# Adjacency tested against zero in SBUF by VectorE, transposed masks moved from PSUM by ScalarE

## The edit

VectorE compares the whole adjacency block with zero in SBUF, in place, in one instruction (`test`); TensorE's turns wait for it in place of the load. The halves of the turned masks are moved from PSUM to `maskT` by ScalarE as copies. The test of block s + 2 stands at the end of VectorE's pass s; ScalarE's moves of block s + 1 stand behind its `weight_high` and ahead of its normalisation of block s - 1.

```diff
@@ -225,6 +225,7 @@
         s_scat = [sem(f"s_scat{i}") for i in range(2 * G)]
         s_tr = [sem("s_trA"), sem("s_trB")]
         s_mask = [sem("s_maskA"), sem("s_maskB")]
+        s_test = sem("s_test")
         s_agg, s_deg, s_rdeg, s_pre, s_x1, s_ln, s_ve, s_pow, s_nmr, s_h = (
             sem(n) for n in ("s_agg", "s_deg", "s_rdeg", "s_pre", "s_x1", "s_ln", "s_ve", "s_pow", "s_nmr", "s_h"))
         s_ht, s_htc, s_lg, s_lgc = (sem(n) for n in ("s_ht", "s_htc", "s_lg", "s_lgc"))
@@ -528,12 +529,20 @@
                 act.activation(half_of(hi, w, half), half_of(raw_w(w), w, half), ACT.Copy,
                                scale=w_scale[:, w:w + 1].bitcast(F32)).then_inc(s_whi, 2 if half is None else 1)
 
+            def mask(s, half):
+                u = s % 2
+                act.wait_ge(s_tr[half], s + 1)
+                wait(act, s_agg, s - 1)
+                act.activation(maskT[:, u, HJ * half:HJ * (half + 1)], mask_ps[half], ACT.Copy).then_inc(s_mask[half], 1)
+
             def turned(t):
                 act.wait_ge(s_xT, t + 1)
                 wait(act, s_z, t - 1)
                 act.activation(xT[:, t % 2], xT_ps[t % 2], ACT.Copy).then_inc(s_xTc, 1)
 
             turned(0)
+            for half in range(2):
+                mask(0, half)
             for t in range(NT):
                 if t + 1 < NT:
                     turned(t + 1)
@@ -544,11 +553,15 @@
                     weight_high(k - 1, q)
                 if q >= 2:
                     weight_norm(k, q - 2)
+                if t == 7 or t == 11:
+                    mask(1, t // 11)
 
             for s in range(LAST + 1):
                 c, r = s - 1, s - 2
                 if s + EARLY < NT:
                     weight_high(s + EARLY)
+                if 2 <= s + 1 < NT:
+                    mask(s + 1, 0)
                 if 0 <= r < NT:
                     act.wait_ge(s_ht, r + 1)
                     wait(act, s_lg, r)
@@ -569,6 +582,8 @@
                     act.wait_ge(s_nmr, c + 1)
                     wait(act, s_hlo, c - 1)
                     wait(act, s_ht, c - 1)
+                    if 2 <= s + 1 < NT:
+                        mask(s + 1, 1)
                     act.activation(h32[:, o], x1[:, o], ACT.Identity, bias=nmr2[:, o:o + 1], scale=rs2[:, o:o + 1]).then_inc(s_h, 1)
 
             act.wait_ge(s_param, 1)
@@ -590,12 +605,11 @@
 
         @block.vector
         def _(dve):
-            def mask(s, half):
+            def test(s):
+
                 u = s % 2
-                wait(dve, s_tr[half], s + 1)
-                wait(dve, s_agg, s - 1)
-                dve.tensor_scalar(maskT[:, u, HJ * half:HJ * (half + 1)], mask_ps[half], 0.0, None,
-                                  ALU.is_gt).then_inc(s_mask[half], 1)
+                dve.wait_ge(s_adj[u], 16 * (s // 2 + 1))
+                dve.tensor_scalar(adj_rows[:, u], adj_rows[:, u], 0.0, None, ALU.is_gt).then_inc(s_test, 1)
 
             def products_split():
 
@@ -652,6 +666,7 @@
             bias_columns()
             row_stats(0)
             row_stats(1)
+            test(0)
             normalise(0)
             low(0)
             dve.wait_ge(s_setP, 3)
@@ -663,8 +678,6 @@
             normalise(1)
             row_stats(2)
             products_split()
-            mask(0, 0)
-            mask(0, 1)
             low(1)
             products_low()
             normalise(2)
@@ -716,10 +729,8 @@
                     if q == 3:
                         low_part(k - 1, 2)
                         low_part(k - 1, 3)
-                if t == 7:
-                    mask(1, 0)
-                if t == 11:
-                    mask(1, 1)
+                if t == 3:
+                    test(1)
 
             def finish_rows(c):
 
@@ -815,13 +826,8 @@
                     weight_scale(low)
                 if 0 <= c < NT:
                     finish_rows(c)
-                if 2 <= s + 1 < NT:
-                    mask(s + 1, 0)
                 if low is not None:
                     low_part(low, 0)
-                if 2 <= s + 1 < NT:
-                    mask(s + 1, 1)
-                if low is not None:
                     low_part(low, 1)
                 if 0 <= r < NT:
                     logits(r)
@@ -834,6 +840,8 @@
                 if low is not None:
                     low_part(low, 2)
                     low_part(low, 3)
+                if s + 2 < NT:
+                    test(s + 2)
 
             n = 0
 
@@ -969,7 +977,7 @@
         def _(pe):
             def transpose_rows(s, half):
                 u = s % 2
-                wait(pe, s_adj[u], 16 * (s // 2 + 1))
+                wait(pe, s_test, s + 1)
                 wait(pe, s_mask[half], s)
                 for j in range(HJ):
                     at = (half * HJ + j) * P
```

## The computation

```python
mask = (adj > 0).astype(x.dtype)
deg = jnp.sum(mask, axis=1, keepdims=True)
agg = mask @ x / jnp.maximum(deg, 1.0)
self_f = x @ W_self + b_self
nb_f = agg @ W_nb + b_nb
out = relu(concatenate([self_f, nb_f], -1) @ W_comb + b_comb)
...
gate_probs = softmax(x @ gate_w + gate_b)
top_v, top_i = top_k(gate_probs, 2); top_w = softmax(top_v)
for e in range(8):
    ce = sum(where(top_i == e, top_w, 0.0), -1)
    h = relu(x @ w1[e] + b1[e])
    out = out + ce[..., None] * (h @ w2[e] + b2[e])
```

## Where the time went without the edit

| | before |
|---|---|
| median of 3 runs | 488.61 us |
| profiled execution | 485.47 us, its span 483.7 us |
| TensorE busy over the span | 364.1 us (75%) |
| VectorE busy | 324.0 us (67%) |
| ScalarE busy | 223.4 us (46%) |
| GpSimd busy | 159.8 us (33%) |
| busy from 86 to 110 us, of 24: TensorE, VectorE, ScalarE | 20.20, 21.13, 15.59 us |
| busy from 130 to 157 us, of 27: TensorE, VectorE, ScalarE | 19.77, 22.22, 15.54 us |
| DMA share from 86 to 110 us, from 130 to 157 us | 0.97, 0.85 |
| mean granted clock of TensorE | 0.910 |

### One profiled run, no edit

How to read it: one execution, slowest core, us unless ns; L and a number is a source line. 1 busy time by engine, 2 the same in 40 slices (tenths; PEclk the granted TensorE clock), 3 DMA queues, 4 the chain that set the end, 5 groups by cost and what they waited for, 6 DMA issues and landing times.

```text
span 483.7 us, 12861 instructions
## 1 busy us (share of the span) xinstructions
PE 364.1 (75%) x3778; PEld 284.5 (59%) x3779; DVE 324.0 (67%) x949; ACT 223.4 (46%) x473; POOL 159.8 (33%) x202
## 2 busy tenths in 40 slices
PE   1717885988676798202998999989999989999980
PEld 1603543867575687101766777667777767677750
DVE  1694667889996998480466676657666657766761
ACT  1226787665672742200444444444444435445540
POOL 3120000332464564850022332233333233333332
PEclk9957997989797989755899999999999999999996
DMA  7993020999797862544334444444444434545410
GB/s 180 342 375 63 0 45 11 218 305 225 193 254 257 192 168 75 168 144 152 122 78 124 131 132 119 130 130 127 130 126 130 122 111 106 146 120 143 124 18 0
DMA packets 41092, 69.40 MB, mean 143 GB/s; under 512 B 5028, under 2 KB 30824, under 8 KB 40936
## 3 DMA queue, kind: packets, MB, share of 16 engines
q1 hardware_dynamic: 31608, 52.19, 31.8%
q0 software_dynamic: 9456, 16.86, 19.4%
HBM read 45.22 MB, written 12.67 MB: 120 GB/s over the span
## 4 chain that ended last, share of the span: by engine, by line
PE 27%; DVE 22%; DMA 19%; issue 12%; ACT 6%; SPq 5%; DVEq 3%; POOL 2%; ACTq 1%; POOLq 0%
DMA out_dram<-XL,dst_now 8%; PE bank L1143 5%; DMA XH<-W1S 4%; PE bank L1132 3%; DMA W1S<-in_L_ffn_w_dram 3%; PE bank L1134 3%; PE bank L1133 3%; DVEq L924 3%; PE bank L1144 2%; DVE W1S L687 2%; ACT w_stage L585 2%; DMA w_stage<-in_x_dram 2%; DVE w_stage L954 2%; PE bank L989 2%; PE bank L988 2%
## 5 line engine op out<-in xcount | busy, mean ns | idle before, releaser
L585 ACT ACTIVATE w_stage<-bank,biasA,scaleA 128x128 f32<-128x128 f32 x312 | 117.5, 456 | 145.1 <-PE bank L1134 145.1
L1132 PE MATMUL bank<-maskT,XH 128*128 128x128 f16 x624 | 122.7, 221 | 10.1 <-issue 5.6
L1143 PE MATMUL bank<-W2S,w_stage 128*128 x312 | 118.2, 380 | 11.8 <-DVE w_stage L956 11.2
L1133 PE MATMUL bank<-maskT,XH 128*128 128x128 f16 x624 | 122.5, 221 | 0.0
L1134 PE MATMUL bank<-maskT,W1S 128*128 128x128 f16 x624 | 122.3, 221 | 0.0
L473 POOL DMA_INDIRECT out_dram<-XL,dst_now x39 | 63.2, 1621 | 171.4 <-DVE XL L941 104.4
L1132 PEld LDWEIGHTS bank<-maskT,XH 128*128 128x128 f16 x624 | 61.8, 99 | 46.4 <-issue 13.9
L1144 PE MATMUL bank<-W2S,w_stage 128*128 x312 | 85.0, 272 | 0.0
L988 PE MATMUL bank<-XH,maskT 128*128 128x257 f16 x256 | 64.9, 292 | 1.8 <-DVE maskT L597 1.1
L989 PE MATMUL bank<-XL,maskT 128*128 128x256 f16 x256 | 64.8, 291 | 0.0
L1133 PEld LDWEIGHTS bank<-maskT,XH 128*128 128x128 f16 x624 | 61.8, 99 | 2.8
(11 more groups left out here) (196 smaller groups left out, 610.5 us busy)
## 6 DMA issues: line engine op xcount, KB each, us to landing
XH<-W1S SPq DMA_DIRECT2D x39, 512.0 KB, 3.2
adj_rows<-in_adj_dram POOLq DMA_DIRECT2D x16, 512.0 KB, 6.0
W2S<-in_L_ffn_w_dram SPq DMA_DIRECT2D x8, 1024.0 KB, 8.5
W1S<-in_L_ffn_w_dram SPq DMA_DIRECT2D x7, 1024.0 KB, 10.4
maskT<-hslots SPq DMA_DIRECT2D x39, 130.0 KB, 2.1
w_stage<-in_x_dram SPq DMA_DIRECT2D x4, 512.0 KB, 9.8
x<-in_x_dram SPq DMA_DIRECT2D x16, 128.0 KB, 3.9
out_dram<-x SPq DMA_DIRECT2D x16, 128.0 KB, 2.4
```

The lines of the kernel that those rows point to most:

```text
L585: ins = act.activation(act32[:, c], src, ACT.Relu, scale=scaleA[:, bass.ds(e, 1)], bias=biasA[:, bass.ds(e, 1), c:c + 1].rearrange("p a c ...
L1132: pe.matmul(dst, hi, xgT[:, u, kd], start=(kd == 0), stop=False)
L1133: pe.matmul(dst, hi, xgT[:, u, KD + kd], start=False, stop=False)
L1143: pe.matmul(bank[5 + u][:], hid_h[:, u, c], both, start=(c == 0), stop=False)
```

## Forecast, written ahead of the run

No engine is full; the order in which VectorE and TensorE release each other decides. Loop 15 us, routing 9 and projection 2, less about 10 hidden, gave plus 16 us: 505 us, range 490 to 522.

## Timing with the edit

The edit cost 4.8% of the run time.

The changed kernel takes 512.08 us (median of 4 runs, 509.84 to 514.63), against 488.43 us before: a ratio of 1.0481, with a 95% interval of 1.043 to 1.0532, or 23.7 us more.

What follows compares the result with a forecast made beforehand.

Steps and rivals of the forecast that it cites:

- The durations: VectorE's test from SBUF estimated at 0.7 us, half of the two old moves; ScalarE's moves at 1.0 us each.
- The loop: Passes after the projection: turns to last product 5.1 us, logits and pieces 1.6, test 0.7, handovers 0.2, so 7.6 us.
- about nine ordinary passes: Passes after the projection without routing: the closed loop costs 1.7 us more in each, 15 us in all.
- The hidden part: Waits for weight loads, already on the chain of waits, hide about 10 us of the added time.
- the charge for the three passes with routing: VectorE's pieces end 6 us after TensorE began its turns; 3 us charged for each pass, 9 us in all.
- ScalarE's 2 us in the projection: In the projection, the moves given to ScalarE were to cost 2 us.
- The other side: VectorE's work alone sets the 14 passes, TensorE has slack: 14 times 0.7 us off, 479 us; faster by over 1%: 0.10.

## Looking back

### Why the prediction was right in direction, and where its sum was off

The main cause is the place of the new test in VectorE's program: it stands last in the pass, behind the logits, which wait for TensorE, and TensorE's next pass waits for it. With the test moved ahead of the logits, and nothing else changed, the kernel took 489.89 us, where the change as made took 512.08 and the kernel before about 488.5. With the moves from PSUM alone given to ScalarE, and no test, it took 489.17 us; with the test alone at the end of the pass, and the moves left to VectorE, 514.59 us.

**The durations held.** The prediction put the test at 0.7 us, half of the two old moves, and ScalarE's moves at 1.0 us; they measured 0.685 and 1.013 us. The Trainium skill, "VectorE: DVE Perf Modes", in its section on the perf-mode tier table, gives 693 ns for such an instruction on 2048 bf16 values that lie in SBUF, in a mode four times as fast as the plain one, and at most the twofold mode where an operand is in PSUM. The trace agrees: 685 ns for 2048 values from SBUF, 687 ns for 1024 from PSUM.

**The loop was there.** The prediction saw that the test waits for the logits, the logits for TensorE's last product, and TensorE's next turns for the test, and put a pass at 7.6 us where it had been 5.94. From one logits to the next the changed kernel took 7.33 us at full clock (111.88 to 119.21 us) and 8.98 us where the clock was lower (102.90 to 111.88 us, granted 0.81). TensorE waited for the test 12 times, 33.3 us in all; the prediction had charged 24 us, 15 for about nine ordinary passes and 9 for three with routing.

**What lengthens the loop is the work between logits and test, more than the wait for the logits.** With the test moved ahead of the two weight pieces (1.4 us a pass) the kernel took 499.51 us; directly behind the logits, ahead of the routing too, 492.83 us; ahead of the logits 489.89 us. By the ratios, the pieces cost 13.3 us, routing and destinations 6.1 us, and the place behind the logits 2.9 us, each give or take about 3 us.

**The hidden part was near for the waits it named.** The prediction let 10 us vanish in waits for weight loads that were on the chain already. TensorE's waits for the weight norms fell by 9.0 us; with its waits for other work of ScalarE and for the old moves, 15.3 us went.

**The terms that were mis-sized.** The sum came to plus 16 us and the measurement to plus 23.7; the time lies in the range of 490 to 522 us, 7 us above the 505 that was forecast. The term with the largest error is the charge for the three passes with routing. The prediction took half of the 6 us by which VectorE's pieces ended after TensorE had begun its turns, 3 us a pass and 9 in all, because TensorE had later waited for the same work. TensorE waited 5.84, 5.65 and 5.47 us there, 17.0 in all:

```profile
125.97 1.03 PE L984 MATMUL bank<-ident_b,adj_rows 128*128 128x128 bf16 x8 [5.84 <-DVE adj_rows L612]
137.70 1.04 PE L984 MATMUL bank<-ident_b,adj_rows 128*128 128x128 bf16 x8 [3.56 <-DVE adj_rows L612]
```

The nine other waits come to 16.4 us, near the 15 charged, but unevenly: 3.56 us in each of the two passes behind a routing, where VectorE works out the destinations ahead of the test, and 0.3 to 2.4 us in the other seven.

One term was missing, TensorE's clock. From the first `pre` (which `finish_rows` writes once per block) to the last, its mean granted clock fell from 0.89 to 0.84, and it was busy 95.72 us for what had taken 88.99, 6.7 us more. The fall follows a wait: by slices of 2 us, the granted clock was at 0.79 from 122 to 124 us, in the wait of 5.84 us, and at 0.50, which is 1.2 GHz, from 124 to 130 us, though TensorE was busy throughout from 126 on; then it was at 1.00 again. The same matmul took 0.42 us at first and 0.27 us behind that:

```profile
126.80 0.42 PE L996 MATMUL bank<-XH,maskT 128*128 128x257 f16 x1
...
130.79 0.27 PE L996 MATMUL bank<-XH,maskT 128*128 128x257 f16 x1
```

The 6.7 us are no rate per wait. With the test ahead of the last two pieces TensorE waited 19.2 us for it and was busy 95.6 us in the same stretch; with the test ahead of the logits it did not wait for it at all and was busy 91.8 us, in an execution of 495.14 us. How much of the 6.7 us the waits bring stays open.

The three windows from one `pre` to the next from a routing on show how waits and clock follow on each other, before (length; TensorE's busy us with its count is next, the granted clock is the last but two):

```profile
111.00:122.05 11.05, 8.96 (x91) 7.76 (x89) 9.94 (x39) 5.42 (x9) 2.67 (x5) 1.00 0.93 222
122.05:130.35 8.30, 5.07 (x32) 4.21 (x33) 7.39 (x25) 4.97 (x7) 3.19 (x5) 0.59 0.71 200
130.35:136.76 6.41, 5.48 (x59) 5.00 (x58) 6.17 (x17) 4.96 (x7) 5.51 (x7) 1.00 0.78 226
```

and after:

```profile
114.58:126.53 11.95, 5.54 (x56) 4.99 (x54) 9.37 (x39) 7.29 (x11) 2.07 (x4) 0.86 0.61 166
126.53:138.25 11.72, 7.59 (x64) 6.25 (x62) 7.04 (x24) 6.61 (x8) 4.19 (x6) 0.79 0.65 170
138.25:148.45 10.20, 8.40 (x62) 6.86 (x61) 5.69 (x15) 7.16 (x9) 4.44 (x7) 0.73 0.70 194
```

Before, 91 matmul records of TensorE fall in the window with the routing, a pass ahead, and only 32 in the next. After, it did 56 in the window with the routing, waited 5.8 us for the test, and did the rest later, at a granted clock of 0.79 and then 0.73 (the clock has two levels, so these are shares of the time at 2.4 and at 1.2 GHz). So the window with the routing grew by only 0.9 us, and the two behind it by 3.4 and 3.8 us, 8.1 together, where the charges of the prediction come to 6.4 (3 for the routing and twice 1.7). The other wrong term is ScalarE's 2 us in the projection: the first `pre` came 0.4 us later.

The errors cancel in part, and that is luck: the waits for the test came out 9.3 us above their charge and the longer busy time of TensorE added 6.7, while 5.3 us more than charged were hidden and the projection cost 1.6 us less.

**The other side fell too.** If VectorE's work had set the passes, 10 us were to come off. In the kernel without the test VectorE was busy 16 us less over the span and the time was 1.0009 of before (0.9978 to 1.004). VectorE at 21 of 24 us was nearly full and still not what decided: TensorE's waits for the weight norms were there as before (15.7 us, 15.9 before).

### What to carry to other kernels

When work moves to another engine, or to an earlier step of a chain, look at its place in the program of an in-order engine before its duration: 0.7 us behind a wait for TensorE, ahead of TensorE's next pass, cost 22 us over 14 passes (512.08 against 489.89), and the same instruction some lines higher cost about nothing. A producer that another engine opens its pass with belongs ahead of the first wait for that engine, and at least ahead of work nobody waits for at once. And look at TensorE's clock behind a new long wait: here its busy time for the same work grew by 6.7 us beside 33.3 us of waiting.

### What the runs showed of the hardware

The test took 0.685 us as a rule, but 0.87 to 0.88 us in four of its 16 instances, each while GpSimd was in an indirect DMA that had begun earlier. One of these from the timeline of the changed kernel:

```profile
136.76 0.88 DVE L612 TENSOR_SCALAR adj_rows<-adj_rows 128x2048 bf16<-128x2048 bf16 x1
```

```profile
135.82 1.33 POOL L437 DMA_INDIRECT hslots<-hrow,dest_i  x1 [2.60 <-DVE dest_i L820]
```

The indirect DMAs of these four took 1.32 to 1.48 us, most others 0.98 to 1.10. Together the four tests lost 0.8 us of the 24, and it is no rule for these DMAs: the test at 147.15 us began 0.06 us after one and took 0.69 us. Nor is the test needed for a long one: the kernel before has six of 1.32 to 1.39 us.

With another instruction of GpSimd the effect is larger. Where the test stands directly behind the logits, it meets the one that writes the low part of `hrow`:

```profile
115.64 0.66 POOL L454 TENSOR_TENSOR hrow<-h,hrow 128x256 f16<-128x256 f32 x1
115.70 1.15 DVE L612 TENSOR_SCALAR adj_rows<-adj_rows 128x2048 bf16<-128x2048 bf16 x1
```

GpSimd's instruction takes 0.66 to 0.67 us whether it meets a test or not. A test that began 0.06 to 0.08 us after it took 1.14 to 1.15 us, one that began 0.40 us after it 0.82 us, and one that began 0.59 us after it 0.68 us: the test loses most of what is left of GpSimd's instruction. The Trainium skill, "SBUF — State Buffer", section "Who interferes with whom", says that VectorE in its modes with two ports and GpSimd share a pair of ports, and that the second to start is blocked until the first is done. The trace agrees for this pair, where only the second is slowed; with the indirect DMAs the test lost only 0.19 us, with some 0.4 us of the DMA left, and what holds it there stays open.
